# Prefix heads alternated with the first own heads, one score product, output products one slot later, place beside the next product, first tiles normalised one ahead

## The chip, the cores and the metric

The kernel runs on all eight cores of one Trainium2 chip, without communication between them. The metric is the device time of the slowest core in microseconds (us). TensorE (PE) multiplies matrices, ScalarE (ACT) evaluates functions and copies, VectorE (DVE) does elementwise work and scans, GpSimd (POOL) issues the casting and indirect DMAs, SyncE (SP) issues the others. Each engine takes its instructions strictly in the written order and waits at semaphores.

## The reference, cut to what matters

```python
def _L0_attn_ref(x, Wq, Wk, Wv, Wo, norm_w):      # B, N, D = 4, 4096, 2048; H = 16; E = 128; CHUNK = 64
    q = jax.nn.silu(x @ Wq.T)
    f = jax.nn.sigmoid(x @ Wk.T)
    log_f = jax.nn.log_sigmoid(f)
    v = x @ Wv.T
    # per head and chunk: A = cumsum(log_f), k = 1 - exp(log_f)
    #   scores = tril((q*exp(A)) @ (k*exp(-A)).T); o = scores @ v + (q*exp(A)) @ S
    #   S = exp(A_last) * S + (k*exp(A_last - A)).T @ v
    o = chunked_gla(q, v, log_f).reshape(b, n, d)
    return rmsnorm(o, norm_w) @ Wo.T
...
x = x + _L0_attn_ref(_layernorm(x), ...)
x = x + _L0_ffn_ref(_layernorm(x), ...)   # 8 experts, top 2 of a softmax gate, and one shared expert
```

## The kernel before

**Division.** A core owns half a sequence: 2,048 tokens, in four quarters of 512. Ahead of them it runs a prefix of 384 tokens (the end of the other half, or zeroes), whose only purpose is the state of each head at the start of the owned half. All weights come from memory as float32 and are cast to bf16 by POOL's DMAs.

**Slots.** The attention part is a loop over NG = 80 slots `g`; `q, h = g // 16, g % 16`. Slots 0 to 15 are the prefix heads, 16 to 79 the heads of quarters 1 to 4. PE's slot `g` (`pe_program`, line 451) issues: the k product of slot g+1 (16 matmuls, 384 or 512 columns), the sum of squares `pe_ss` of slot g-1, the transposes of kd (kT), the score product (owned quarters only, lines 484 and 486, one 64-wide and one 128-wide matmul for each of four tiles of 128 tokens), the first half of q of slot g+1, the state update u = kT x v (line 497), the second half of q, then in even slots the v product of two heads (line 378), in slots h = 2, 5, 8, 11 the transposes of a normalised x tile of the next quarter (`pe_ln`), in slot h = 0 of quarters 2 to 4 the whole output product with Wo of the quarter before (`pe_wo_block`: 16 products of 16 matmuls), then the output product of the slot (lines 515 and 517: scores x v, and Sp x qt), and in h = 1 to 3 the rest of the routing of the quarter before (`pe_left`).

**ACT's slot** (line 768): ob and sq of slot g-1 (`act_ob`, from the output product), tanh of k (`act_th1`), copy of kT, two gate functions of slot g+1 (`act_gates`), four Sp (state times G), tanh of q, copy of v, and the parts of the layer norm.

**DVE's slot** (line 1079): the mask product (scb, line 1092), the gates of slot g+1 (lines 872, 873), the state (four dependent products, line 918), then `dve_chain` of slot g+1: the scan over 1,040 columns (line 882), G (892 to 894), kd (899); then qq and qt (924, 930). In slots h = 1, 4, 7, 10 the statistics come first and the normalisation last. In `dve_wo_block`, `dve_place` (the computation of a token's row in xs) follows the fourth product of a tile. In h = 1 to 3 `dve_left` comes last in the slot.

**Banks.** k, q, v, ln, Wo, x2, gate and rank products take three PSUM banks in turn (`take`, line 314 and on): each waits until the product three takes before it is read.

**Loads.** POOL keeps two wk, two wq and one wv buffer filled, each load waiting for the product that frees its buffer; wk and wv are loaded for the prefix heads and again for quarter 1. The sixteen rows of Wo are loaded in quarter 1. SP waits for the 17th k product and then issues 40 DMAs of zeroes (0.5 MB each) to xs. Every engine but DVE waits at the start for the constants and for the loads of nw and gw (`d_cst`).

**Expert part.** `pe_ffn` (line 543): shared expert on the first 1,024 tokens, eight experts with 640 places each, shared expert on the rest, then the mix.

## Time and profile before

| | us |
|---|---|
| median of 3 runs | 2697.24 (2696.95 to 2824.03) |
| the profiled execution | 2698.84 |
| its span, slowest core (1) | 2697.3 |
| spans of the other cores | 2684.6 to 2697.0 |
| PE busy | 2440.7 (90%) |
| DVE busy | 1055.4 (39%) |
| ACT busy | 713.3 (26%) |

Busy time is the union of an engine's instructions; a busy PE can still run at half clock, so the granted clock (1.00 is 2.4 GHz, 0.50 is 1.2 GHz) is to be read with it. A share of busy time is an average over stages; the stages here are the start (to 38.56 us), the prefix (to 192.50), quarter 1 (to 494.29), quarters 2 to 4 with the output block of the quarter before in each (to 1441.43) and the expert part.

### The profile page before, as it was taken

To read this page: it belongs to the slowest core of one execution; us is meant where nothing else is said; L and a number is where in the kernel's file an instruction comes from. 1 tells how busy PE (TensorE), PEld (TensorE's weight loads), DVE (VectorE), ACT (ScalarE), POOL (GpSimd) and SP (SyncE) were. 2 spreads that over 40 slices of the span, in tenths; PEclk is the share of its full clock that TensorE was granted. 3 is DMA by queue.
4 is the path that set the end of the run, shared out by engine and by line. 5 is a ranking of instruction groups with operands and counts; after the bars stand their busy time and mean duration, and the time that the engine had idled before them with its cause. 6 is when DMAs were issued, how large, how long until landed. Compare 5 with 4: busy or idle time off the path is not lost.

```text
span 2697.3 us, 44412 instructions; the slowest of 8 cores (2684.6 to 2697.3 us)
## 1 busy us (share of the span) xinstructions
PE 2440.7 (90%) x16048; PEld 1453.4 (54%) x16048; DVE 1055.4 (39%) x2094; ACT 713.3 (26%) x1354; POOL 341.5 (13%) x571
## 2 busy tenths in 40 slices
PE   4678677988899899989988999999999999999976
PEld 3455444545564555545644447666675676665432
DVE  4555334565654655555553131211211111111356
ACT  2434333234541554234422101111111112111000
POOL 1111011011110211011111101101111011011220
PEclk9889888999999999999989999999999999999988
DMA  6779999667764876568689779697797897989987
GB/s 125 133 133 203 217 221 160 137 188 141 135 116 141 184 123 116 126 169 154 109 166 250 192 213 171 144 177 161 148 186 161 154 179 154 187 164 230 225 290 263
DMA packets 114876, 461.77 MB, mean 171 GB/s; under 512 B 12880, under 2 KB 12896, under 8 KB 104416
## 3 DMA queue, kind: packets, MB, share of 16 engines
q0 software_dynamic: 81248, 295.25, 62.3%
q1 hardware_dynamic: 33408, 163.59, 17.5%
q8 instruction: 137, 2.24, 0.3%
q14 instruction: 83, 0.68, 0.1%
HBM read 611.39 MB, written 109.05 MB: 267 GB/s over the span
## 4 chain that ended last, share of the span: by engine, by line
PE 71%; DMA 13%; DVE 9%; issue 4%; ACT 2%; DVEq 0%; SPq 0%; POOL 0%; ACTq 0%; POOLq 0%
PE ps L573 25%; PE ps L600 13%; PE ps L378 10%; PE ps L386 8%; PE ps L352 5%; DMA wv<-wv_t 5%; PE ps L363 4%; DVE FW L882 3%; DMA out<-acc 3%; DMA out<-y 2%; PE ps L538 1%; DVE Tt L918 1%; DMA xb<-x_own 1%; PE ps L484 1%; DMA gg<-eo,idx 1%
## 5 line engine op out<-in xcount | busy, mean ns | idle before, releaser
L573 PE MATMUL ps<-xg,wr 128*128 128x320 bf16 x4096 | 557.7, 299 | 0.0
L573 PEld LDWEIGHTS ps<-xg,wr 128*128 128x128 bf16 x4096 | 400.8, 98 | 156.9
L352 PE MATMUL ps<-xT,wk 128*128 128x512 bf16 (+1 forms) x1280 | 296.2, 388 | 39.4 <-DVE qt L930 36.3
L378 PE MATMUL ps<-wv,xT 128*128 128x256 bf16 x2432 | 297.5, 287 | 23.2 <-DMA wv<-wv_t 21.2
L378 PEld LDWEIGHTS ps<-wv,xT 128*128 128x128 bf16 x2432 | 248.6, 103 | 73.0 <-issue 26.8
L600 PE MATMUL ps<-wr,gb 128*128 128x512 bf16 x1280 | 277.6, 379 | 1.0 <-DVE gb L1138 1.0
L830 ACT ACTIVATE sil<-ps 128x320 bf16<-128x320 f32 (+1 forms) x160 | 75.0, 469 | 706.3 <-PE ps L573 643.0
L1138 DVE TENSOR_TENSOR gb<-sil,ps 128x320 bf16<-128x320 bf16 x128 | 62.4, 488 | 492.3 <-PE ps L573 492.3
L1281 POOL DMA_DIRECT2D wr<-w_t x240 | 127.4, 544 | 965.4 <-PE ps L573 564.4
L363 PE MATMUL ps<-xT,wq 128*128 128x512 bf16 x1024 | 242.0, 379 | 0.0
L386 PE MATMUL ps<-wo,ob 128*128 128x512 bf16 x1024 | 227.3, 381 | 0.5
L352 PEld LDWEIGHTS ps<-xT,wk 128*128 128x128 bf16 x1280 | 126.6, 102 | 178.7 <-issue 69.6
L600 PEld LDWEIGHTS ps<-wr,gb 128*128 128x128 bf16 x1280 | 125.1, 98 | 150.2 <-issue 1.3
L882 DVE TENSOR_TENSOR_SCAN FW<-AB,rst 128x1040 f32<-128x1040 f32 x80 | 185.5, 2318 | 0.1
L386 PEld LDWEIGHTS ps<-wo,ob 128*128 128x128 bf16 x1024 | 98.8, 98 | 116.9 <-issue 3.5
L1092 DVE TENSOR_TENSOR scb<-ps,mask 128x512 bf16<-128x512 f32 x64 | 44.2, 690 | 253.1 <-PE ps L486 253.1
L1168 DVE CAST eos<-ps 128x512 bf16<-128x512 f32 x80 | 55.3, 692 | 221.9 <-PE ps L600 221.9
L363 PEld LDWEIGHTS ps<-xT,wq 128*128 128x128 bf16 x1024 | 93.2, 98 | 90.6
L600 PE MATMUL ps<-wr,g 128*128 128x512 bf16 x512 | 118.9, 396 | 22.1 <-DVE y L1180 12.1
L791 ACT ACTIVATE Sp<-Tt,G 128x128 bf16<-128x128 f32 x192 | 76.8, 401 | 161.6 <-DVE Tt L918 155.5
L573 PE MATMUL ps<-s3x,wr 128*128 128x512 bf16 x512 | 113.4, 385 | 4.1 <-DVE g L1138 4.1
L573 PE MATMUL ps<-s0x,wr 128*128 128x512 bf16 x512 | 114.1, 386 | 3.2 <-DMA s0x<-x2d 3.2
(143 smaller groups left out, 2346.0 us busy)
## 6 DMA issues: line engine op xcount, KB each, us to landing
wr<-w_t POOLq DMA_DIRECT2D x240, 512.0 KB, 21.8
wv<-wv_t POOLq DMA_DIRECT2D x80, 512.0 KB, 9.0
wk<-wk_t POOLq DMA_DIRECT2D x80, 512.0 KB, 9.6
wq<-wq_t POOLq DMA_DIRECT2D x64, 512.0 KB, 7.4
xs<-x2T SPq DMA_DIRECT2D x40, 512.0 KB, 50.1
y1d<-y SPq DMA_DIRECT2D x20, 1024.0 KB, 3.9
xst<-xs SPq DMA_DIRECT2D x40, 512.0 KB, 16.6
eo<-eos SPq DMA_DIRECT2D x40, 512.0 KB, 3.3
```

Of the source, the lines that this page charges most:

```text
L352: ins = t.matmul(self.ps[:, b, 0:w], self.wk[g % 2][:, k * 128:(k + 1) * 128], self.xT[q % 2][:, k, 0:w], start=(k == 0), stop=(k == 15))
L363: ins = t.matmul(self.ps[:, b, :], self.wq[g % 2][:, k * 128:(k + 1) * 128], self.xT[q % 2][:, k, :], start=(k == 0), stop=(k == 15))
L378: ins = t.matmul(self.ps[:, b, (i % 2) * 256:(i % 2 + 1) * 256], self.xT[q % 2][:, k, i * 128:(i + 1) * 128], self.wv[:, k * 256:(k + 1) * ...
L386: ins = t.matmul(self.ps[:, b, :], self.ob[:, f, tt * 128:(tt + 1) * 128], self.wo[:, f, dg * 512:(dg + 1) * 512], start=(f == 0), stop=(f ...
L573: ins = t.matmul(ps[:, bk, 0:w], self.wr[c % NRING][:, k * 128:(k + 1) * 128], rhs, start=(k == 0), stop=(k == 15))
L600: ins = t.matmul(ps[:, bk, :], lhs, self.wr[c % NRING][:, dg * 512:(dg + 1) * 512], start=(ic == 0), stop=(ic == 7))
L791: a.mul(self.Sp[:, i * 128:(i + 1) * 128], src, self.G[:, g % 2, i:i + 1]).then_inc(self.a_sp, 1)
L830: a.activation(self.sil[n % 2][:, 0:w], self.ps[:, self.bank[0, b, ic, s], 0:w], AF.Silu).then_inc(self.a_sil, 1)
L882: v.tensor_tensor_scan(self.FW[:, :], self.AB[:, :], self.rst[:, :], 0.0, OP.mult, OP.add).then_inc(self.v_scan, 1)
L1138: v.tensor_tensor(dst, self.sil[n % 2][:, 0:w], self.ps[:, self.bank[1, b, ic, s], 0:w], OP.mult).then_inc(self.v_g, 1)
L1168: v.tensor_copy(self.eos[m % 2][:, dg * 512:(dg + 1) * 512], self.ps[:, self.bank["y", b, tt, dg], :]).then_inc(self.v_eo, 1)
L1281: p.dma_start(self.wr[c % NRING][:, :], src).then_inc(self.d_wr[c % NRING], 16)
```

## The change

- Slots are ordered by a list `QH`: the first 32 alternate prefix head h and head h of quarter 1, the others stand as before. wk and wv are loaded once for the two. The prefix has its own transposed x (`xpT`) and v (`vp`). `VAT` says in which slot which v product is made: in quarter slots with even h and prefix slots with odd h.
- The score product is one matmul of 128 x 128 per tile. What was an untouched zero block of bank 3 now gets numbers; the scan is started with 2^-32 (`SMALL`) instead of 1, and the mask, G and a new tile Gs carry 2^64 (`BACK`), so that masked entries stay finite. `dve_chain` has one small operation more (Gs), which waits for G.
- The output product of slot g-1 (`pe_o`) is issued in slot g, behind the k product of slot g+1; `pe_ss` moves behind the second half of q. On ACT, `act_ob` moves behind `act_th1`.
- `pe_ln` and `pe_left` move ahead of the first half of q; `act_ln` and `act_left` behind `act_gates`; `dve_left` ahead of `dve_state`.
- `dve_place` moves ahead of the fourth Wo product's sum.
- At the start: the constants are made first and cleared memory later; statistics of a tile run ahead of the norm of the one before (`dve_stats0`, `dve_norm0`, `act_rs0`); the prefix tiles and the four tiles of quarter 1 are all normalised before slot 0, with v(0,0) and v(1,0); PE waits for d_cst only before the first Wo product.
- SP issues its zeroes in fives, each behind a k product (from the 4th on, every third), and loads its first two x tiles after the last prefix head.

```diff
+QH = [(g % 2, g // 2) for g in range(32)] + [(g // 16, g % 16) for g in range(32, NG)]
...
+    def pe_o(self, t, g):
+
+        q, h = QH[g]
+        vt = self.v_of(q, h // 2)
+        vc = (h % 2) * 128
+        t.wait_ge(self.v_mask, own(g))
+        t.wait_ge(self.a_sp, 4 * own(g))
+        if own(g) > 1:
+            t.wait_ge(self.a_sq, own(g) - 1)
...
+        self.pe_v(t, 0, 0)
         self.pe_k(t, 0)
-        for g in range(NG):
-            q, h = g // 16, g % 16
-            J = g // 2
+        for i in range(4):
+            self.pe_ln(t, 1, i, self.xp[3 + i])
+        self.pe_v(t, 1, 0)
+        for g, (q, h) in enumerate(QH):
...
             if g + 1 < NG:
                 self.pe_k(t, g + 1)
-            if g > 16:
-                self.pe_ss(t, g - 1)
+            if g and QH[g - 1][0]:
+                self.pe_o(t, g - 1)
...
                 for i in range(4):
                     c = i * 128
-                    t.matmul(ps[0:64, 3, c:c + 64], self.kd[:, c:c + 64],
-                             self.qt[g % 2][:, c:c + 64], start=True, stop=True)
-                    ins = t.matmul(ps[:, 3, c + 64:c + 128], self.kd[:, c:c + 128],
-                                   self.qt[g % 2][:, c + 64:c + 128], start=True, stop=True)
+                    ins = t.matmul(ps[:, 3, c:c + 128], self.kd[:, c:c + 128],
+                                   qt[:, c:c + 128], start=True, stop=True)
                 ins.then_inc(self.t_sc, 1)
-            if 16 <= g + 1 < NG:
+            if h in (2, 5, 8, 11) and 0 < q < 4:
+                self.pe_ln(t, q + 1, h // 3, self.xb)
+            if q >= 2 and 1 <= h <= 3:
+                self.pe_left(t, q - 1, h, self.take)
+            if nextq:
                 self.pe_q(t, g + 1, 0)
...
+        self.act_rs0(a, 0)
+        self.act_rs0(a, 1)
+        self.act_ln(a, 0, 0)
+        self.act_rs0(a, 2)
+        self.act_ln(a, 0, 1)
+        self.act_ln(a, 0, 2)
+        self.act_rs0(a, 3)
+        self.act_v(a, 0, 0)
+        self.act_rs0(a, 4)
+        self.act_rs0(a, 5)
+        self.act_th1(a, 0)
+        a.wait_ge(self.v_cst, 2)
+        self.act_gates(a, 0)
+        self.act_rs0(a, 6)
+        for i in range(4):
+            self.act_ln(a, 1, i)
+        self.act_v(a, 1, 0)
...
-            if g > 16:
-                self.act_ob(a, g - 1)
             if g + 1 < NG:
                 self.act_th1(a, g + 1)
+            if g and QH[g - 1][0]:
+                self.act_ob(a, g - 1)
...
+        v.wait_ge(self.v_G, g + 1)
+        v.tensor_scalar(self.Gs[:, g % 2, 0:nt], Gt[:, 0:nt], BACK, None, OP.mult)
...
+                if dg == 3 and tt >= 2:
+                    self.dve_place(v, n - 2)
                 v.wait_ge(self.t_wo, m)
...
-                if dg == 3 and tt >= 2:
-                    self.dve_place(v, n - 2)
...
             if g + 1 < NG:
                 self.dve_gates(v, g + 1)
+            if q >= 2 and 1 <= h <= 3:
+                self.dve_left(v, q - 1, h)
             self.dve_state(v, g)
...
+        if i >= 2:
+            p.wait_ge(self.t_k, 2 * (i - 2) + 2 if i - 2 < 16 else i - 2 + 17)
+        p.dma_start(self.wk[i % 2][:, :], self.wk_t[i % 16, :, :]).then_inc(self.d_wk[i % 2], 16)
...
         s.wait_ge(self.v_cst, 2)
+        for i in range(SLOTS // 128):
+            if i % 5 == 0:
+                s.wait_ge(self.t_k, 3 * (i // 5) + 4)
+            s.dma_start(self.xs[i * 128:(i + 1) * 128, :], self.x2T[:, :]).then_inc(self.d_zero, 16)
+
+        s.wait_ge(self.t_u, 31)
         self.sp_x(s, 0)
         self.sp_x(s, 1)
-        s.wait_ge(self.t_k, 17)
-        for i in range(SLOTS // 128):
-            s.dma_start(self.xs[i * 128:(i + 1) * 128, :], self.x2T[:, :]).then_inc(self.d_zero, 16)
```

## Rows read from the trace of the kernel before

**Rows 1.** Windows by stage: length, busy (x instructions) by engine, PEclk, DMA, GB/s.

```profile
38.56:192.50 153.94, 113.17 (x794) 78.44 (x795) 81.39 (x171) 56.19 (x104) 20.77 (x39) 0.88 0.71 123
192.50:494.29 301.79, 241.05 (x1637) 147.39 (x1636) 136.37 (x264) 114.19 (x222) 37.40 (x70) 0.90 1.01 197
600.81:804.20 203.39, 185.89 (x1374) 116.88 (x1373) 117.16 (x253) 98.44 (x193) 28.47 (x50) 0.97 0.75 131
1441.43:2697.00 1255.57, 1215.94 (x7607) 716.20 (x7604) 291.60 (x433) 169.70 (x294) 164.96 (x264) 0.98 0.85 191
```

**Rows 2.** DMA queues, whole span: kind: packets, MB, share of 16 engines.

```profile
q0 software_dynamic: 81248, 295.25, 62.3%
q1 hardware_dynamic: 33408, 163.59, 17.5%
```

**Rows 3.** Waits, whole span: who waits <- for what: us in total, times, longest.

```profile
PE ps L352 <- DVE qt L930: 36.3, 10, 4.3
PE ps L378 <- DMA wv<-wv_t: 21.2, 8, 6.6
PE ps L395 <- DVE cnt L976: 13.5, 8, 1.7
PE ps L395 <- DVE qt L930: 10.3, 3, 3.4
```

**Rows 4.** Chain of work, longest pieces, quarter 2: start, us, what.

```profile
719.10 6.99 PE ps L378 x64
...
751.36 6.99 PE ps L378 x64
777.78 6.99 PE ps L378 x64
```

**Rows 5.** Timeline of one slot without v, quarter 4: start, us, instruction [idle before].

```profile
1264.06 3.62 PE L352 MATMUL ps<-xT,wk 128*128 128x512 bf16 x16
1264.96 0.59 ACT L699 ACTIVATE sq<-ps 128x512 bf16<-128x512 f32 x1
1268.38 0.58 ACT L778 COPY kT<-ps 128x512 bf16<-128x512 bf16 x1
1270.46 0.42 DVE L873 TENSOR_SCALAR AB<-AB 128x512 f32<-128x512 f32 x1
1270.69 0.39 PE L497 MATMUL ps<-v,kT 128*128 128x128 bf16 x4
1271.39 0.35 DVE L918 SCALAR_TENSOR_TENSOR Tt<-T,G,ps 128x128 f32<-128x128 f32 x1 [0.51 <-PE ps L497]
1273.08 2.32 DVE L882 TENSOR_TENSOR_SCAN FW<-AB,rst 128x1040 f32<-128x1040 f32 x1
1275.88 0.69 DVE L899 TENSOR_TENSOR kd<-FW 128x512 bf16<-128x512 f32 x1
1277.42 0.69 DVE L930 TENSOR_TENSOR qt<-ps,FW 128x512 bf16<-128x512 f32 x1 [0.24 <-DVE ps L924]
1278.37 0.19 PE L484 MATMUL ps<-qt,kd 128*64 128x64 bf16 x1 [0.59 <-DVE qt L930]
```

**Rows 6.** Timeline of the start.

```profile
9.63 2.47 DVE L855 BATCH_NORM_STATS2 st<-xp 128x6 f32<-128x512 bf16 x4
21.89 1.28 ACT L639 ACT_TABLE_LOAD   x1 [21.89 <-DMA gw<-gw_t]
32.63 5.57 ACT L649 COPY xT<-ps 128x1024 bf16<-128x1024 bf16 x6
38.56 8.20 PE L378 MATMUL ps<-wv,xT 128*128 128x256 bf16 x48 [1.94 <-ACT xT L649]
```

**Rows 7.** Instruction groups: shapes xcount | busy us, mean ns | idle before.

```profile
L484 PE MATMUL ps<-qt,kd 128*64 128x64 bf16 x256 | 55.1, 215 | 13.8 <-DVE qt L930 13.8
L474 PE MATMUL ps<-iden,kd 128*128 128x128 bf16 x304 | 30.4, 220 | 23.7 <-DVE kd L899 23.7
```

**Rows 8.** Timeline, quarter 2: the k product behind a slot with ln.

```profile
741.24 4.99 PE L352 MATMUL ps<-xT,wk 128*128 128x512 bf16 x16 [4.26 <-DVE qt L930]
```

More of the change, by code:

```diff
@@ L25 @@
 FAR = 65536.0
+SMALL = 2.0 ** -32
+BACK = 2.0 ** 64
 SB0 = 16512
@@ L49, with w_index, v_index @@
 MIXES = ((0,), (1,), (2,), (3, 4), (5,), (6,), (7, 8), (9,))
+QH = [(g % 2, g // 2) for g in range(32)] + [(g // 16, g % 16) for g in range(32, NG)]
+ON, PO, PH, TC = [], [], [], []
+_at = {}
+_on = _tc = 0
+for _g, (_q, _h) in enumerate(QH):
+    PO.append(_at.get("own"))
+    PH.append(_at.get(_h))
+    TC.append(_tc)
+    _tc += 4 if _q else 3
+    if _q:
+        _on += 1
+        _at["own"] = _g
+    ON.append(_on)
+    _at[_h] = _g
+VU = [(0, 0), (1, 0)]
+VAT = {}
+for _g, (_q, _h) in enumerate(QH):
+    _u = None
+    if _q == 0 and _h % 2 == 1 and _h < 15:
+        _u = (0, _h // 2 + 1)
+    elif _q and _h % 2 == 0 and _h < 14:
+        _u = (_q, _h // 2 + 1)
+    elif 0 < _q < 4 and _h == 14:
+        _u = (_q + 1, 0)
+    if _u:
+        VAT[_g] = _u
+        VU.append(_u)
+VN = {u: i for i, u in enumerate(VU)}
 def t_count(g, n):
-    return 3 * min(g, 16) + 4 * max(g - 16, 0) + n + 1
+    return TC[g] + n + 1
 def own(g):
-    return g - 15
+    return ON[g]
+def w_index(g):
+    return g // 2 if g < 32 else g - 16
+def v_index(q, j):
+    return j if q < 2 else (q - 1) * 8 + j
 def wo_count(q, tt, dg):
@@ L187, in __init__ @@
         self.d_cst = sem("d_cst")
-        self.d_xp = [sem("d_xp%d" % i) for i in range(3)]
+        self.d_xp = [sem("d_xp%d" % i) for i in range(7)]
         self.d_xb = sem("d_xb")
@@ L417, in pe_wo_block @@
         t.wait_ge(self.d_wo, 256)
+        t.wait_ge(self.d_cst, 32)
         t.wait_ge(self.a_sq, 16 * q)
@@ L680, in act_th1 @@
     def act_th1(self, a, g):
-        w = 512 if g >= 16 else 384
+        w = 512 if QH[g][0] else 384
         a.wait_ge(self.t_k, g + 1)
-        if g > 16:
+        if g and own(g - 1):
             a.wait_ge(self.v_qq, own(g - 1))
@@ L780, in act_program @@
                 self.act_gates(a, g + 1)
+            if h in (2, 5, 8, 11) and 0 < q < 4:
+                self.act_ln(a, q + 1, h // 3)
+            if q >= 2 and 1 <= h <= 3:
+                self.act_left(a, q - 1, h)
             if q:
-                a.wait_ge(self.v_G, g + 1)
-                a.wait_ge(self.v_T, t_count(g - 16, (3 if g < 32 else 4) - 1))
-                if g > 16:
-                    a.wait_ge(self.t_o, own(g - 1))
+                a.wait_ge(self.v_kd, g + 1)
+                a.wait_ge(self.v_T, t_count(PH[g], 3 if QH[PH[g]][0] else 2))
+                if own(g) > 1:
+                    a.wait_ge(self.t_o, own(g) - 1)
                 for i in range(4):
@@ L867, in dve_gates @@
     def dve_gates(self, v, g):
[L868 removed]
+        nt = 4 if QH[g][0] else 3
         v.wait_ge(self.a_w, g + 1)
@@ L875, in dve_chain @@
     def dve_chain(self, v, g):
-        q, h = g // 16, g % 16
+        q, h = QH[g]
         nt = 4 if q else 3
         v.wait_ge(self.v_f2, g + 1)
-        if g > 16:
+        if g and own(g - 1):
             v.wait_ge(self.v_qt, own(g - 1))
@@ L887, in dve_chain @@
         end = self.part(self.FW, 520 + 64, [[65, nt]])
-        if g >= 18:
+        if g >= 2 and own(g - 2):
             v.wait_ge(self.a_sp, 4 * own(g - 2))
@@ L891, in dve_chain @@
             v.wait_ge(self.v_G, g)
-        v.tensor_tensor(Gt[:, 0:1], self.ql[:, q % 2, h:h + 1], first[:, 0:1], OP.mult)
-        v.tensor_tensor(Gt[:, 1:nt], end[:, 0:nt - 1], first[:, 1:nt], OP.mult)
+        v.scalar_tensor_tensor(Gt[:, 0:1], self.ql[:, q % 2, h:h + 1], BACK, first[:, 0:1], OP.mult, OP.mult)
+        v.scalar_tensor_tensor(Gt[:, 1:nt], end[:, 0:nt - 1], BACK, first[:, 1:nt], OP.mult, OP.mult)
         v.tensor_copy(self.ql[:, (q + 1) % 2, h:h + 1], end[:, nt - 1:nt]).then_inc(self.v_G, 1)
+        v.wait_ge(self.v_G, g + 1)
+        v.tensor_scalar(self.Gs[:, g % 2, 0:nt], Gt[:, 0:nt], BACK, None, OP.mult)
         if g:
             v.wait_ge(self.t_kT, g)
-        if g > 16:
+        if g and own(g - 1):
             v.wait_ge(self.t_sc, own(g - 1))
@@ L906, in dve_state @@
         v.wait_ge(self.v_G, g + 1)
-        if g >= 16:
-            v.wait_ge(self.v_T, t_count(g - 16, (3 if g < 32 else 4) - 1))
-        if g > 16:
+        if q:
+            v.wait_ge(self.v_T, t_count(PH[g], 3 if QH[PH[g]][0] else 2))
+        if g and own(g - 1):
             v.wait_ge(self.a_sp, 4 * own(g - 1))
@@ L1076, in dve_program @@
-        v.wait_ge(self.v_cst, 3)
+        self.dve_consts(v)
+        self.dve_stats0(v, 0)
+        self.dve_stats0(v, 1)
+        self.dve_norm0(v, 0)
+        self.dve_stats0(v, 2)
+        self.dve_norm0(v, 1)
+        self.dve_norm0(v, 2)
+        self.dve_clear(v)
+        v.wait_ge(self.v_cst, 2)
+        self.dve_stats0(v, 3)
+        self.dve_stats0(v, 4)
+        self.dve_norm0(v, 3)
+        self.dve_stats0(v, 5)
+        self.dve_norm0(v, 4)
+        self.dve_stats0(v, 6)
+        self.dve_norm0(v, 5)
@@ L1077, in dve_program @@
+        self.dve_norm0(v, 6)
         self.dve_gates(v, 0)
         self.dve_chain(v, 0)
-        for g in range(NG):
-            q, h = g // 16, g % 16
-            if h in (1, 4, 7, 10) and q < 4:
+        for g, (q, h) in enumerate(QH):
+            if h in (1, 4, 7, 10) and 0 < q < 4:
                 L = ln_index(q + 1, h // 3)
-                v.wait_ge(self.d_xb, 16 * (L - 2))
+                v.wait_ge(self.d_xb, 16 * (L - 6))
                 v.wait_ge(self.v_xn1, L)
```

290 lines of the change are left out of this document (145 added, 145 removed).

## The prediction

> **What bounds the kernel now.** I read the busy time by stage first [rows 1], then the DMA queues [rows 2], then what the TensorE waited for [rows 3], then instructions in order of time [rows 4 to 6]. The reader is to see three regimes. From 1441.43 us on (the expert part, 1255.57 us) TensorE is busy 1215.94 us at clock 0.98 [rows 1]; the change touches nothing there. From 38.56 to 192.50 us the sixteen prefix heads run: 9.6 us each, TensorE busy 74%, DMA 0.71, clock 0.88, so a chain of dependences paces them. From 192.50 to 494.29 us the sixteen own heads of quarter 1 run: 18.9 us each against 14.5 us in quarter 2 (203.39 us from the v product of head 2 to that of the next quarter's head 0: 14 slots without the output block), and the DMA share is 1.01 [rows 1]: this stage is bound by transfers, 20 MB of zeroes for xs beside the weights. Later, heads cost little more than TensorE's work.
>
> The sum is made against the profiled execution (2698.84 us, span 2697.3); the median is 2697.24, so the two are taken as equal.
>
> **Step 1, the start.** Before, ACT waits for the gw load until 21.89 us [rows 6] because ACT and PE wait for d_cst; the first v product starts at 38.56 us [rows 1, 6], k of slot 1 at about 49. The change takes that wait away, clears memory later, and keeps a statistics ahead of each normalisation. Three prefix tiles: statistics 2.75 us each (four of 2.47 us in all [rows 6], and their sum 0.26) from the landing of the first, about 10 us (estimate: before, they ran from 9.63 us without waiting); norms at about 16, 21 and 22 us, first v product at about 26 us, and v (8.2 us, mostly at the low clock [rows 6]) and k bring TensorE to about 37 us. But four own tiles are now also normalised ahead of slot 0: DVE clears (some 7 us of memsets, moved) and then needs about 3.6 us a tile, statistics and norm, to about 45 us, and ACT does its eight copies (six took 5.57 us [rows 6]) only after the gates of head 0 and the last of the inverse deviations (43.8 us), so to 52 us; then v(1,0) takes 10 us, mostly at the low clock. Slot 0 starts at about 62 us, 13 us later than before. This is a cost that buys the merge. It could be 55 (the copies earlier) to 70.
>
> **Step 2, the merged prefix.** Prefix and own heads of quarter 1 alternate, so 16 loads of wk and 8 of wv (16 MB) are made once instead of twice. The software queue moved 295.25 MB in 62.3% of 2697.3 us, 0.176 MB per us; the hardware queue 0.347 [rows 2]. A pair (prefix head, own head) now needs 2.1 MB of weights, 11.9 us, xb 0.75 us, and up to 1.75 MB of zeroes, 5.0 us: 17.7 us. TensorE work of a pair: k 3.47 (16 at 0.217 [rows 5]) and for 384 columns 2.6; q 3.46; v half of 6.99 [rows 4] and half of 5.2; small products 1.7; with ln 17.4 us in all. So neither is far from the other, and the chain of DVE and ACT decides. From [rows 5]: the state starts 0.70 us after u, the scan 1.69 after that (1.24 for the three tiles of a prefix head), kd 2.80 after the scan, qt 1.54 after kd and the score product 0.95 after qt. The new Gs product adds a dependent small operation before kd, 0.24 us by the gap in front of qt. The tile kd is read by TensorE 0.94 us after it starts. Four kinds of slot step, u to u:
> prefix to own without v: score product starts 7.45 us after u, next u 0.3 later, plus 0.4 for gates held behind ob on ACT: 8.15 (TensorE alone 5.1);
> prefix to own with v: TensorE 10.3;
> own to prefix without v: the mask and the gates go ahead of the state on DVE, 1.65 instead of 0.70 after u, then kT and half of q: 9.15 (TensorE alone 6.0);
> own to prefix with v: TensorE 13.0.
> Two pairs hold one of each: 40.6 us, eight times 325 us. Statistics and norms of the next quarter (2.7 us and a norm on DVE, table loads of 1.28 us [rows 6]), and ln in own slots: 15 us; lost clock 5 us; one v less at the end: -2.4. From u of slot 0 (67.9) to u of slot 32, 343 us; slot 32 begins some 6 us before its u, at 405 us. Before it began at 494.29 [rows 1]. Step 1 and 2 together: -89 us. The floor is TensorE alone, some 61 us less (275 us of work, ln and ends beside it); the ceiling keeps the idle of the stage before, 301.79 minus 241.05 = 61 us [rows 1], on top.
>
> **Step 3, one score product.** Before, eight matmuls in two shapes followed each other every 0.14 us without overlap; the first shape alone was busy 55.1 us [rows 7], both 107 us for 64 heads. Transposes of the same 128 columns are busy 100 ns each, waits behind them included [rows 7], and a quarter of a 0.217 us product of 512 columns back to back: 0.24 us a head instead of 1.13, so -0.9 us of TensorE per head. The masked block holds numbers now, kept finite by the factors SMALL and BACK, and the old clearing of bank 3 goes. The mask product stays 0.69 us.
>
> **Step 4, output product one slot later.** It no longer waits for Sp (0.58 us per short slot). But ob is now behind the tanh of k on ACT and ahead of the kT copy. Worked through one quiet short slot, with the end of k's issue (its start and 16 times 0.217) as zero, from [rows 5]: before, the kT copy was at 0.86 us, the second DVE gate product 2.08 later and 0.34 long, the state at 3.87, behind u. Now ob takes that place for 0.58 us and sq (0.59 us, overlapped a little) follows, the kT copy comes at 1.93 and DVE's gates end at 4.35. Now the state starts at 4.35, the scan 6.04, kd 9.08 (with the 0.24), kT on TensorE 10.02, qt 10.62, the score product 11.57. TensorE, whose slot got shorter, has finished k and o of the next slot at 8.86: it waits 1.16 us for kd and 1.32 us for qt. A pair has 23.45 us of TensorE work where it had 25.25; with 2.5 + 0.16 us of waits it takes 26.1 us, where it took 26.42 (751.36 to 777.78 [rows 4]). So nearly all of the 1.8 us from step 3 turns into a wait for DVE: -0.3 us a pair. If the chain hid, it would be -3.
>
> **Step 5, ln moved ahead of q.** Where ln stood in a short slot, k of the next slot needed the bank of q and waited 4.3 us for qt (10 times, 36.3 us [rows 3]), and then ran at the low clock: 16 matmuls in 4.99 us instead of 3.62 [rows 8]. Now the bank that k takes is that of the first ln. The pair at 719.10 took 32.26 us [rows 4] and will take 27.7 (26.1, less than 1 us of ln, 1.3 us of table load on ACT now on the chain); the other one likewise. With the third head's place on DVE ahead of the state (+2.4 us, clock 1) the pair sequence of a quarter comes to 190 us against 203.39 [rows 1]; I take -11 for quarters 2 and 3, with 2 us for clock, and 0 for quarter 4, which has no ln.
>
> **Step 6, block with the output weights, and the rest of it.** place beside the next product frees the rank bank: x2 waited 1.7 us eight times, 13.5 us [rows 3]; DVE has 2.6 us of slack there. In the slot after, gate, x2 and q need four banks of three, and q waits for the copy of the gate logits, which DVE does after the gates: about 3.5 us, where x2 waited 3.4 for qt [rows 3]. The stretch from the block's start to the v product of head 2 ends 2 us earlier for that, 0.9 for the score product, 3.4 for place, less ln before v (0.95) and lost clock: -3.9, -3.9, -4.8, and -2.5 for the last. No DMA is added: SP's two x loads move behind the prefix (t_u 31), 2 MB, 6 us of transfer, with some 30 us before DVE reads them; zeroes go out in fives from slot 3 on, each behind a wait for k, so that SP blocks nothing else.
>
> Sum: -89 - 22 - 15 = -126; 2697 - 126 = 2571 us.
>
> **A rule weighed.** [Rows 1] show 0.98 of full clock with TensorE busy 97% over the expert part, which all eight cores run at once. The Trainium skill ("TensorE: Matmul & The Clock Gate", section "Seeing it yourself") states that once three cores of a die run dense matmuls the clock goes to 13/16. By that rule the 1,140 us of matmuls outside the expert part would take 263 us more, and this change, which packs them, would lose; the trace disagrees with it.
>
> **Rivals.**
> TensorE-bound: the chain of DVE hides everywhere. 61 us less in the merge and 2.5 us less in 18 pairs: 2465 us. Against it: DVE is in strict order and state, scan, kd, qt already pace short slots.
> Transfers still pace the merge: +61 us, 2632 us. For it: v waited 21.2 us for wv [rows 3]; against it, 17.7 us of transfers in 21.3 us.
> Waits of 2.5 us drop the clock in each quiet pair: a fall cost 1.4 us after 4.26 us of idleness [rows 8]; 18 pairs, +30 us, 2601 us. Waits of 0.6 us dropped nothing.
> Slower than before: TensorE stays at 1.2 GHz through the merge, since it idles in every second slot. Its 275 us would become 550, so slot 32 begins at 612 us: 2778 us. Before, the clock was 0.88 to 0.90 in these stages [rows 1], so a quarter of the time at the low level. It decides for slower once more than 126 us are lost, 46% of the merge's matmul time.
> A clock of 13/16 in dense stages, from the rows a scale on 1,140 us of matmuls, 60 us of it under waits: +200 us, 2771 us. [Rows 1] never show it in undisturbed stretches.
>
> **Chances.** Forecast 0.70 (its own range 2535 to 2605), TensorE-bound 0.10, transfers 0.08, clock falls in pairs 0.08, slower by low clock 0.03, 13/16 0.01. Range 2515 to 2635: it takes in the transfers and the clock falls, and leaves out the bare end of the first rival and the two slow ones, 0.14, and the tails of the others. A change of 2% (2643 or 2751 us) is what the measurement can tell: faster 0.93, same 0.03, slower 0.04.
>
> **What would show it.** Right: k of slot 1 starts near 62 us, the first product after the merge near 405 us, DMA share about 0.8 between, pairs of 26 us in quarter 4 with waits for kd and qt of 1.2 and 1.3 us, score product 0.24 us, no wait of k for qt of 4 us. Wrong: if TensorE waits for wk, wq or wv in the merge; if the merge takes less than 300 or more than 370 us; if quiet pairs are at 23.5 or above 27 us.

## The result and the profile after

The changed kernel takes 2623.18 us (median of 4 runs, 2619.89 to 2905.99) against 2697.32 us for the kernel before beside it: a ratio of 0.9722, 95% interval 0.9699 to 0.9744. It is faster by 74 us, where 126 us were forecast; the forecast of 2571 us is 52 us short, and the range of 2515 to 2635 us holds the time. Here and below, ratios leave out executions in which cores were slowed by a lower granted clock, which is why a ratio can differ from the quotient of its medians.

Busy time by stage of the kernel after (core 5, span 2619.3 us), with the columns of [rows 1]: the merge, from k of slot 1 to the v product of slot 32; quarter 2 from the v product of head 2 to that of the next head 0, as in [rows 1]; the expert part.

```profile
59.95:425.51 365.56, 307.39 (x2222) 196.99 (x2221) 213.84 (x448) 152.08 (x304) 39.63 (x75) 0.96 0.87 169
525.04:722.41 197.37, 177.31 (x1284) 110.31 (x1283) 116.64 (x243) 94.48 (x187) 28.52 (x50) 0.95 0.80 134
1363.80:2619.30 1255.50, 1217.74 (x7604) 716.44 (x7604) 290.04 (x424) 168.43 (x291) 161.40 (x262) 0.99 0.85 191
```

The expert part takes 1255.50 us where it took 1255.57. Quarter 2's stretch fell from 203.39 to 197.37 us, and its clock from 0.97 to 0.95. The software DMA queue of the kernel after, against [rows 2]:

```profile
q0 software_dynamic: 76640, 278.47, 60.7%
```

295.25 minus 278.47 is 16.8 MB, the weights no longer loaded twice. TensorE's waits over the whole span:

```profile
PE ps L550 <- DVE kd L981: 64.4, 41, 3.3
PE ps L561 <- DVE qt L1012: 38.2, 34, 1.3
PE ps L639 <- DMA s0x<-x2d: 9.3, 2, 6.8
PE ps L408 <- DVE qt L1012: 8.9, 8, 3.3
PE ps L419 <- DVE lg L1031: 8.8, 3, 2.9
```

Of [rows 3], k's wait for qt (36.3 us), v's for wv and x2's for cnt are gone or small. In their place stand kd (kT's matmul L550, 23.7 us before [rows 7]) and qt (the score product L561, 13.8 before [rows 7]): together 102.6 us against 37.5. TensorE has less to do and waits more for the same VectorE chain.

Where the 74 us came from is told by the starts of the v products (L434) in the chain that ended last. The first row is slot 32, which follows the merge; the second and third are the head 2 and the head 0 products around quarter 2's stretch; the next is head 2 of quarter 3; the last five are quiet pairs of quarter 4:

```profile
425.51 7.01 PE ps L434 x64
525.04 7.01 PE ps L434 x64
...
722.41 7.01 PE ps L434 x64
821.68 7.01 PE ps L434 x64
...
1145.33 7.01 PE ps L434 x64
1173.17 7.01 PE ps L434 x64
1201.08 7.01 PE ps L434 x64
1227.19 7.01 PE ps L434 x64
1254.98 7.01 PE ps L434 x64
```

The same products of before started at 503.67, 600.81, 804.20 and 901.27 us. This table is the account by stage:

| to | before, at | after, at | gained in this stage | forecast |
|---|---|---|---|---|
| v product of slot 32 | 503.67 | 425.51 | 78.2 | 89 |
| v product, quarter 3, head 0 | 804.20 | 722.41 | 3.6 | 14.9 |
| v product, quarter 4, head 0 | 1104.60 | 1015.95 | 6.9 | 14.9 |
| last block with Wo | 1375.29 | 1295.27 | -8.6 | 4.8 |
| expert part | 1491.00 | 1416.66 | -5.7 | 2.5 |

(1491.00 and 1416.66 are the first long piece of the chain in the expert part.) The sum is 74.4 us. The stages are short of the forecast by 11, 11, 8, 13 and 8 us. So the start and the merge alone bring more than the whole gain: behind them 37 us were forecast, and 4 us were lost. Quarter 4 has become slower than it was: its quiet pairs take 27.84, 27.91, 26.11 and 27.79 us where each took 26.42. That is no accident of one core: on all eight, the third of these pairs takes 26.1 us and the others 27.8 to 28.0.

One quiet short slot (the one ahead of the next v product) shows why. Timeline of the kernel after, quarter 4: start, us, instruction, idle before in brackets. Behind it stand two windows of 2 us with the columns of [rows 1], whose last three are PEclk, DMA share and GB/s.

```profile
1165.76 0.38 PE L550 MATMUL ps<-iden,kd 128*128 128x128 bf16 x4 [1.15 <-DVE kd L981]
1166.76 0.68 ACT L769 ACTIVATE ob<-ps,nw 128x512 bf16<-128x512 f32 x1
1167.34 0.38 PE L561 MATMUL ps<-qt,kd 128*128 128x128 bf16 x4 [1.20 <-DVE qt L1012]
1167.57 3.42 PE L419 MATMUL ps<-xT,wq 128*128 128x512 bf16 x8
1167.81 0.60 ACT L858 COPY kT<-ps 128x512 bf16<-128x512 bf16 x1
```

```profile
1166.00:1168.00 2.00, 0.80 (x9) 0.51 (x7) 0.91 (x3) 1.73 (x4) 0.00 (x0) 0.94 0.92 145
1168.00:1170.00 2.00, 2.00 (x7) 0.67 (x5) 1.03 (x3) 1.74 (x4) 0.00 (x0) 0.50 1.04 207
```

TensorE waits 1.15 us for kd and 1.20 us for qt, as forecast (1.16 and 1.32), with four small transposes between. Then the clock falls from 0.94 to 0.50 (1.2 GHz), and eight q matmuls take 3.42 us instead of 1.89. And ACT makes ob, sq and only then the copy of kT, at 1167.81, though kT's transposes had ended at 1166.14.

What this costs in all is seen in the groups of the k and q products, before (first two rows) and after (name, busy us, mean ns, idle before):

```profile
L352 PE MATMUL ps<-xT,wk 128*128 128x512 bf16 x1024 | 252.2, 403 | 39.2 <-DVE qt L930 36.3 <-DMA wk<-wk_t 1.9 <-ACT xT L649 0.7
L363 PE MATMUL ps<-xT,wq 128*128 128x512 bf16 x1024 | 242.0, 379 | 0.0
L408 PE MATMUL ps<-xT,wk 128*128 128x512 bf16 x1024 | 233.0, 381 | 4.1 <-DVE qt L1012 3.3 <-DVE y L1114 0.6
L419 PE MATMUL ps<-xT,wq 128*128 128x512 bf16 x1024 | 272.5, 414 | 11.3 <-DVE lg L1031 8.8 <-ACT th L758 1.8 <-ACT xT L722 0.7
```

The k products lost 19 us of low clock, as step 5 wanted, but the same number of q products took 30 us more: the low clock moved from k to q, and grew by 11 us.

### The profile page after: what moved, and what is told of

It reads as the page before. It is cut to its first block, busy times and chain, and to the rows that moved or that the text cites. A ratio compares the mean times of both kernels' runs of the same rounds, so it can differ in the third digit from the quotient of the medians.

```text
span 2619.3 us, 44072 instructions; the slowest of 8 cores (2609.2 to 2619.3 us)
## 1 busy us (share of the span) xinstructions
PE 2396.3 (91%) x15792; PEld 1423.7 (54%) x15792; DVE 1072.8 (41%) x2173; ACT 700.2 (27%) x1348; POOL 319.3 (12%) x539
## 3 DMA queue, kind: packets, MB, share of 16 engines
q0 software_dynamic: 76640, 278.47, 60.7%
## 4 chain that ended last, share of the span: by engine, by line
PE 68%; DVE 11%; DMA 8%; issue 6%; ACT 5%; DVEq 1%; SPq 0%; ACTq 0%; POOL 0%; POOLq 0%
PE ps L639 25%; PE ps L666 13%; PE ps L434 9%; PE ps L442 8%; PE ps L408 5%; PE ps L419 5%; DVE FW L962 4%; DMA out<-acc 3%; DMA out<-y 2%; DVE Tt L1000 2%; PE ps L604 1%; DVE ps L1006 1%; DVE qt L1012 1%; DMA xp<-x_own 1%; ACT AB L747 1%
## 5 line engine op out<-in xcount | busy, mean ns | idle before, releaser
L419 PE MATMUL ps<-xT,wq 128*128 128x512 bf16 x1024 | 272.5, 414 | 11.3 <-DVE lg L1031 8.8
L1248 DVE TENSOR_TENSOR gb<-sil,ps 128x320 bf16<-128x320 bf16 x128 | 62.5, 488 | 492.3 <-PE ps L639 492.3
L434 PE MATMUL ps<-wv,xT 128*128 128x256 bf16 x2048 | 235.5, 277 | 2.4 <-ACT xT L722 2.4
L408 PE MATMUL ps<-xT,wk 128*128 128x512 bf16 x1024 | 233.0, 381 | 4.1 <-DVE qt L1012 3.3
L434 PEld LDWEIGHTS ps<-wv,xT 128*128 128x128 bf16 x2048 | 201.7, 100 | 28.7 <-issue 2.5
L419 PEld LDWEIGHTS ps<-xT,wq 128*128 128x128 bf16 x1024 | 100.8, 104 | 121.6 <-issue 44.4
L408 PEld LDWEIGHTS ps<-xT,wk 128*128 128x128 bf16 x1024 | 97.9, 98 | 113.7 <-issue 7.4
L928 ACT CAST eos<-ps 128x512 bf16<-128x512 f32 x80 | 46.9, 587 | 217.4 <-PE ps L666 217.4
L758 ACT ACTIVATE th<-ps 128x512 bf16<-128x512 f32 (+1 forms) x80 | 46.1, 577 | 214.0 <-DVE ps L1006 114.6
```

Of the source, the lines that this page charges most:

```text
L408: ins = t.matmul(self.ps[:, b, 0:w], self.wk[i % 2][:, k * 128:(k + 1) * 128], self.x_of(q)[:, k, 0:w], start=(k == 0), stop=(k == 15))
L419: ins = t.matmul(self.ps[:, b, :], self.wq[i % 2][:, k * 128:(k + 1) * 128], self.xT[q % 2][:, k, :], start=(k == 0), stop=(k == 15))
L434: ins = t.matmul(self.ps[:, b, (i % 2) * 256:(i % 2 + 1) * 256], self.x_of(q)[:, k, i * 128:(i + 1) * 128], self.wv[:, k * 256:(k + 1) * 2 ...
L1248: v.tensor_tensor(dst, self.sil[n % 2][:, 0:w], self.ps[:, self.bank[1, b, ic, s], 0:w], OP.mult).then_inc(self.v_g, 1)
```

## The experiments

Two theories stood against each other. **A:** the short slots are set by the chain ob, kT copy, gates, state, scan, kd, qt over ACT and DVE, and the missing 52 us are a few microseconds at places of this chain, with the clock falls that its waits bring. **B:** what is left is TensorE's own work, transfers or memory traffic, so shorter chains free nothing.

### ob behind the gates

```diff
-            if g and QH[g - 1][0]:
-                self.act_ob(a, g - 1)
             a.wait_ge(self.t_kT, g + 1)
...
             if g + 1 < NG:
                 self.act_gates(a, g + 1)
+            if g and QH[g - 1][0]:
+                self.act_ob(a, g - 1)
```

> The changed kernel with ob and sq of the slot before moved behind the gates on ACT. Theory A (the chain of ACT and DVE sets the short slots; ob and sq, 1.07 us, stand in it ahead of the kT copy): the waits for kd and qt in a quiet pair of quarter 4 fall from 1.15 to 1.6 and 1.1 to 1.2 us to about 0.5 and 1.1 us, pairs of 27.8 us fall to 25.4 to 26, and some 25 short slots and the merge gain together 20 to 45 us: 2580 to 2603 us. Theory B (the waits come from DVE's own sequence from the state on, ACT's order is hidden): less than 5 us.

Measured: 2591.34 us, ratio 0.9608 (0.9585 to 0.9631), 32 us less than the changed kernel. In quarter 4 the chain's v products (first fence), and the waits over the span (second):

```profile
1123.41 7.01 PE ps L434 x64
1148.72 7.01 PE ps L434 x64
1174.23 7.01 PE ps L434 x64
```

```profile
PE ps L550 <- DVE kd L981: 54.6, 41, 3.2
PE ps L561 <- DVE qt L1012: 38.8, 34, 1.2
```

Pairs of 25.31 and 25.51 us: less than before (26.42) and than after (26.11 at best). The pair behind them takes 27.03 us (to 1201.26), so falls of the clock have become fewer but not gone. The merge gained too: the v product of slot 32 starts at 417.50 us on this core 6, where the changed kernel has 421.68; over the eight cores it is 3 to 8 us earlier. Theory A. The wait for kd was 62.5 us on the same core of the changed kernel. The wait for qt hardly moves, since qt follows kd by a fixed distance while TensorE has only four transposes to do between them.

### Gs behind kd

```diff
-        v.wait_ge(self.v_G, g + 1)
-        v.tensor_scalar(self.Gs[:, g % 2, 0:nt], Gt[:, 0:nt], BACK, None, OP.mult)
...
                         self.halves(self.FW, 1, 779, nt), OP.subtract).then_inc(self.v_kd, 1)
+        if q:
+            v.wait_ge(self.v_G, g + 1)
+            v.tensor_scalar(self.Gs[:, g % 2, 0:nt], Gt[:, 0:nt], BACK, None, OP.mult)
```

(In the prefix slots, which don't use it, Gs is left out altogether, and ACT's Sp products now wait for qt instead of kd.)

> The changed kernel with the Gs product of DVE behind kd, and only in slots with an output. Theory A (every 0.24 us in front of kd is on the path of short slots, and falls of the clock hang on the length of the wait): 0.25 us in some 40 slots, 10 us, and up to 10 us more where the clock no longer falls: 2603 to 2613 us. Theory B (TensorE's work is the bound and DVE is waited for by chance): no more than 2 us.

Measured: 2605.5 us, ratio 0.9659 (0.9635 to 0.9682), 17 us less. The wait for kd fell from 62.6 us on the same core 4 of the changed kernel (64.4 on its slowest core) to 47.5 us:

```profile
PE ps L550 <- DVE kd L979: 47.5, 37, 2.8
```

What one tiny operation in front of kd costs can be read in one slot: with Gs (0.17 us long) kd starts 0.42 us after the copy of ql (1220.14 to 1220.56 us), without it 0.10 (1220.19 to 1220.29), and qt 1.96 against 1.70 us after it. A quiet pair without a fall takes 25.84 us instead of 26.11, 0.27 less. The rest of the 17 us is falls that no longer come (on core 4 two of four quiet pairs have one, where three had) and the merge, whose end is 1 to 10 us earlier on each core.

### left at the end of its slot again

```diff
             if h in (2, 5, 8, 11) and 0 < q < 4:
                 self.pe_ln(t, q + 1, h // 3, self.xb)
-            if q >= 2 and 1 <= h <= 3:
-                self.pe_left(t, q - 1, h, self.take)
...
             if h == 0 and q >= 2:
                 self.pe_wo_block(t, q - 1)
+            if q >= 2 and 1 <= h <= 3:
+                self.pe_left(t, q - 1, h, self.take)
```

(and the same for ACT and DVE.)

> The changed kernel with the rest of the routing (pe_left, act_left, dve_left) at the end of the slot again, as before the change. Theory A (its move ahead of q and of the state is what made the stretch from the k product after the output block to the v product of head 2 31.75 us long instead of 25.94): about 4 to 6 us in each of three quarters, and 1 to 2 us in the pair after it: 12 to 24 us faster, 2599 to 2611 us. Theory B (the stretch got longer by the ln transposes that now stand in it, and by table loads): less than 4 us.

Measured: 2611.88 us, ratio 0.9678 (0.9641 to 0.9716), 11 us less than the changed kernel, though the intervals overlap. In the profile of core 2, quarter 3, v of head 0 to v of head 2:

```profile
713.71 7.01 PE ps L434 x64
809.18 7.02 PE ps L434 x64
```

95.47 us against 99.27 (821.68 minus 722.41) in the changed kernel and 97.07 before. On the same core 2 the changed kernel takes 99.30 us (720.45 to 819.75). The move of left cost 3.8 us a quarter, a little under the 4 to 6 expected. The changed kernel's own timeline shows how (quarter 3, the slot ahead of the v product of head 2, TensorE):

```profile
815.10 0.57 PE L460 MATMUL ps<-gw,x2T 128*128 128x8 bf16 x16 [2.67 <-ACT xT L722]
816.01 3.57 PE L419 MATMUL ps<-xT,wq 128*128 128x512 bf16 x8 [0.35 <-ACT xT L722]
```

The small gate product now stands ahead of q and waits 2.67 us for ACT, and q behind it runs at the low clock. At the end of the slot left waits too (5.61 us for qt once, in this experiment), but behind u and q, on which DVE and ACT work meanwhile.

### Filling products against the clock's fall

```diff
+            if q >= 2 and h % 2 == 0:
+                for i in range(12):
+                    t.matmul(ps[:, 7, 128:256], self.iden[:, :], self.iden[:, :], start=True,
+                             stop=True, skip_group_check=True)
             t.wait_ge(self.v_kd, g + 1)
```

(and once more ahead of the wait for qt.) The added products disturb the sums of squares of the same bank, so the norm's factor has other values here; nothing is left out.

> The changed kernel with 24 more matmuls of 128 columns into an unused part of bank 7 in each even slot of quarters 2 to 4: 12 ahead of the transposes of kd, 12 ahead of the score product, where TensorE waits 1.2 to 1.6 and 1.2 us (0.67 us each at full clock). They compute nothing that is used. Theory A (in pairs of 27.8 us the clock falls because TensorE stands nearly idle for 2.7 us, and that costs 1.7 us): the clock stays up, pairs of 27.8 us fall to about 26.2 us, in all some 10 to 20 us faster although work was added. Theory B (the extra 1.7 us of those pairs is a longer chain, the low clock is only seen beside it): the same time, or up to 5 us slower.

Measured: 2605.06 us, ratio 0.966 (0.9641 to 0.9679), 18 us less, by work added. The chain in quarter 4:

```profile
1138.42 7.01 PE ps L434 x64
1164.53 7.01 PE ps L434 x64
1190.98 7.01 PE ps L434 x64
```

26.11 and 26.45 us, and the two behind them 26.10 and 26.14: the very 26.1 of the forecast, once the clock doesn't fall. So the pairs of 27.8 us are 26.1 and one fall. (The falls in the merge, where nothing was added, are not in the 18 us.)

### The score product in two shapes again

```diff
-                    ins = t.matmul(ps[:, 3, c:c + 128], self.kd[:, c:c + 128],
-                                   qt[:, c:c + 128], start=True, stop=True)
+                    t.matmul(ps[0:64, 3, c:c + 64], self.kd[:, c:c + 64],
+                             qt[:, c:c + 64], start=True, stop=True)
+                    ins = t.matmul(ps[:, 3, c + 64:c + 128], self.kd[:, c:c + 128],
+                                   qt[:, c + 64:c + 128], start=True, stop=True)
```

> The changed kernel with the score product in two matmuls per tile again (the clearing of bank 3 is back at the start). If TensorE were the bound everywhere, 0.9 us in each of 64 slots would come back: 58 us slower, 2681 us. Theory A (in short slots TensorE waits for DVE, so only slots with a v product lose, and the wait in front of it is refilled): 20 to 40 us slower, 2643 to 2663 us.

Measured: 2646.24 us, ratio 0.9782 (0.9764 to 0.9799), 0.6% or 16 us above the changed kernel by the ratios. 0.9 us a head in 64 heads would be 58 us. Quiet pairs of quarter 4:

```profile
1164.25 7.01 PE ps L434 x64
1191.14 7.01 PE ps L434 x64
1218.37 7.01 PE ps L434 x64
```

These are 26.89 and 27.23 us (core 0), 0.8 to 1.1 us over a pair without a fall, with 1.8 us more work. But the four quiet pairs together take 109.3 us on core 5, where the changed kernel takes 109.65 there: the added work took the place of the waits, and of two of the three falls. On core 5 the kernel is 14.4 us late at the v product of slot 32 (439.86 against 425.51), which is the whole 0.9 us of 16 heads; quarters 2 and 3 add 3.4 and 7.1, quarter 4 and the tail give 3.0 and 3.2 back. So step 3's saving reached the end in full in the merge, and by some 7 us of 43 in the 48 heads behind it. The 16 us are less than theory A's 20 to 40.

### Three parts alone, in the kernel before

Zeroes in fives from the fourth k product on:

```diff
-        s.wait_ge(self.t_k, 17)
         for i in range(SLOTS // 128):
+            if i % 5 == 0:
+                s.wait_ge(self.t_k, 3 * (i // 5) + 4)
```

> The kernel before with one part of the change alone: the zeroes for xs go out in fives, from the 4th k product on every third, instead of all 40 behind the 17th. Theory A (quarter 1 was bound by transfers of 21 MB of zeroes beside the weights, while the prefix stage left 29% of the DMA engines free): 24 of the 60 us of zero transfers move into slack, quarter 1 shortens from 302 to 240 to 265 us, 2635 to 2665 us; so a large part of the gain of the merge is to be had without it. Theory B (what the merge gained is the filling of the idle slots of the prefix chain): less than 15 us, 2682 us or more.

Measured: 2682.01 us, ratio 0.9912 (0.9891 to 0.9934), a gain of 0.9% or 24 us. That lies between the theories (32 to 62 us, or less than 15). The prefix and the stage after it, with the columns of [rows 1]:

```profile
38.56:192.50 153.94, 110.70 (x765) 75.94 (x763) 77.16 (x163) 54.41 (x100) 19.70 (x37) 0.87 0.93 182
192.50:480.86 288.36, 246.92 (x1684) 151.61 (x1711) 146.88 (x285) 120.04 (x235) 40.45 (x75) 0.92 1.01 179
```

The DMA share of the prefix rose from 0.71 to 0.93, and v of slot 32 started at 480.86 us (core 2), where before it had started at 500.50 on the same core and at 503.67 on the slowest: 20 to 23 us. Behind the prefix the DMA share is 1.01 still, so transfers bind that stage with its zeroes thinned out too. Of the 78 us of the merge, the paced zeroes alone would have brought some 20.

place ahead of the fourth Wo product's sum (`dve_place` before `v.wait_ge(self.t_wo, m)` in place of after the sum):

> The kernel before with dve_place ahead of the fourth product of a tile alone. The step of the prediction: eight waits of 1.7 us of the x2 transposes for the rank bank go, 13.5 us faster, 2684 us. Rival: what follows waits for DVE anyway (statistics, xn), less than 4 us.

Measured: 2691.15 us, ratio 0.9954 (0.9936 to 0.9972), 12 us by the ratio, near the 13.5 expected. From the v product of head 0 to that of head 2 in quarter 3 it takes 93.7 us (804.23 to 897.94) where it took 97.1: 3.4 us a block, just as forecast.

ln ahead of q, on PE and ACT:

```diff
+            if h in (2, 5, 8, 11) and q < 4:
+                self.pe_ln(t, q + 1, h // 3, self.xb)
             if 16 <= g + 1 < NG:
                 self.pe_q(t, g + 1, 0)
```

> The kernel before with the ln transposes ahead of the first half of q alone (and their copies behind the gates on ACT). The step of the prediction: seven to ten waits of 3.3 to 4.3 us for the bank of q and the low clock behind them (1.4 us each) go, in quarters 2 and 3 about 6 us for each of four pairs, in quarter 1 hidden behind transfers in part: 20 to 40 us faster, 2657 to 2677 us. Rival: the wait moves to kd and qt as in the changed kernel, and the gain is under 10 us.

Measured: 2677.1 us, ratio 0.99 (0.9882 to 0.9917), a gain of 1.0% or 27 us. The chain in quarter 2 (L378 is v):

```profile
654.40 6.99 PE ps L378 x64
682.07 6.99 PE ps L378 x64
708.49 6.99 PE ps L378 x64
735.95 6.99 PE ps L378 x64
```

The last pair, at 708.49, runs from head 10 to head 12 like the one that took 32.26 us at 719.10 [rows 4]; it takes 27.46, and the forecast had 27.7. The one at 654.40 also has ln now and takes 27.67, the one between, without ln, 26.42. Quarter 2's stretch from the v product of head 2 to that of the next head 0 takes 192.91 us (595.89 to 788.80) against 203.39: 10.5 us, where step 5 had 11.

### The two chain edits together, and more

ob later and Gs later in one kernel:

> Both edits of the two runs before this at once: the copy ob goes behind the gate functions on ScalarE, and the scaling Gs goes behind the kd subtraction on VectorE. Theory A (the chain G, kd, kT, qt of a short slot sets its length, and each of the two edits takes work out of it) expects about 32 + 17 = 49 us less than the changed kernel if the two savings lie on different stretches, so 2575 us; where they shorten the same wait, TensorE's wait for kd in the short slots, less: some 2582. Theory B (what is left is TensorE's own work) expects no more than the first edit alone, 2591.

Measured: 2567.78 us, ratio 0.9501 (0.9476 to 0.9527). That is 55 us less than the changed kernel by the medians and 60 by the ratios, where the two alone sum to 49; what made the sum larger than its parts was not looked into.

With left at the end of its slot as well:

> The run beside it (ob later, Gs later), and the left part of the output block at the end of its slot again as in the kernel before. Theory A (left ahead of q makes the q products of slots 33 to 35 wait for the logits copy and fall to the low clock) expects another 10 to 12 us less than the run beside it, as the edit gave alone. Theory B (with the two other edits ScalarE is early enough, so left's place no longer matters) expects within 3 us of it.

Measured: 2564.08 us, ratio 0.9487 (0.9459 to 0.9514). 3.7 us less than without it, inside the interval: whether left's place still matters here isn't settled. Here is TensorE in both slots of a quiet pair of this kernel, quarter 4, and two windows, each a whole pair (columns: window, length and PE busy, clock, DMA, GB/s):

```profile
1166.07 0.39 PE L550 MATMUL ps<-iden,kd 128*128 128x128 bf16 x4
...
1176.08 0.38 PE L561 MATMUL ps<-qt,kd 128*128 128x128 bf16 x4 [1.23 <-DVE qt L1013]
```

```profile
1155.32:1180.39 25.07, 23.71 (x179) 1.00 0.72 127
1180.39:1205.30 24.91, 23.57 (x179) 1.00 0.74 126
```

The slot behind the v product (1166.07) doesn't wait at all; the other keeps 1.23 us for qt and the clock stays. A pair takes 24.91 to 25.07 us with TensorE busy 23.6 to 23.7: of the 2.5 us of wait that the forecast left in a pair, 1.3 are left. On cores 3 and 7 one other quiet pair takes 27.1 us, so a fall can still come.

The filling products on top, here without start and stop flags, so that they add to unused columns and disturb nothing:

```diff
+                    t.matmul(ps[:, 7, 128:256], self.iden[:, :], self.iden[:, :], start=False,
+                             stop=False, skip_group_check=True)
```

on ob and Gs:

> Ob later and Gs later, and 24 matmuls of 128 columns into unused columns of a bank in the even slots of quarters two to four, 12 ahead of the wait for kd and 12 ahead of that for qt; here they add to what stands there, so no other result is touched. Theory A (part of the time left is the clock's fall after those two waits, 17 us in the changed kernel) expects the granted clock to stay near full and a pair of heads near 25.2 us throughout: 5 to 12 us less than without them. Theory B (with the shorter waits the clock no longer falls) expects the added products to cost up to 24 x 0.06 = 1.4 us a pair where the waits are shorter than the filling, some 5 to 15 us more.

Measured: ratio 0.9501 (0.9467 to 0.9536), the same as without them (0.9501). Neither theory's time came (5 to 12 us less, or 5 to 15 more); of theory B it is the first half, that there was little left for the filling to mend, that fits. And on all three edits:

> All four edits: ob later, Gs later, left at the end of its slot, and the filling products. If the gains add, about 2555 to 2560 us; the run with left but without the filling says what the filling is worth here. Theory B (one thing, the short slots' chain, was behind all of them) expects no less than the best of the other three.

Measured: 2560.56 us, ratio 0.9467 (0.944 to 0.9495): less than without the filling by 3.5 us by the medians and by 5 by the ratios, which the intervals can't tell from nothing. So the filling that gave 18 us in the changed kernel gives no gain that these runs can show once the waits are shorter. The kernel to keep is the one with ob and Gs later and left back, 5.1% faster than before and 2.4% faster than the changed one (0.9487 over 0.9722), with no work added.

## Why the prediction was right, and what it mis-sized

The way of the change and the bounds were right, and so was the largest term, the merge. But 2623 us is outside the 2535 to 2605 us that the forecast gave itself with a chance of 0.70; the whole range held the time because it had room for the rival with clock falls, and that rival came. One of the prediction's own signs of being wrong came too: quiet pairs above 27 us. And the stages behind the merge, in which steps 3 to 6 were to bring 37 us, came out 4 us longer.

**Step 1, the start: right.** Slot 0 was to start at 62 us; k of slot 1 starts at 59.78 us, and the first v product at 24.80 (forecast 26).

**Step 2, the merge: mechanism right, TensorE's busy time mis-sized.** From u of slot 0 to u of slot 32 it was to take 343 us; it took 357.3 (66.05 to 423.32). Of the forecast's 343, 282 were TensorE's work and 5 the low clock, which leaves 56 of waits. Measured in the same stretch, TensorE was busy 299.86 us and waited 57.4, so the waits were right and the busy time was 13 us too small. The granted clock was 0.96, which is 8% of the time at half speed, 29 us, in which up to 15 us are lost. At their full-clock times (1.89 us for eight q matmuls, 7.15 and 5.40 us for a v product) the q and v products of the stretch would have been busy 159 us, and were busy 169: 10 us of low clock in these two alone, where 5 were forecast. The rest of the 13 us was not traced. The rival "transfers still pace the merge" did not come: the DMA share was 0.87 (forecast 0.8), and TensorE has no wait for wk, wq or wv there. The waits were no floor either. With ob and Gs later the v product of slot 32 starts 8 to 20 us earlier, core by core (412.87 against 421.68 us on core 6).

**Step 3, one score product: right behind the merge, too cautious in it.** On the timeline q starts 0.23 us after it (forecast 0.24), and in the short slots the time went where the forecast sent it, into a wait for DVE. The two-shape run shows how much reached the end: 16 us of 58, nearly all of it in the merge.

**Step 4, ob one slot later: right in its working, incomplete in its consequence.** The waits of 1.15 and 1.20 us in the order worked out, 26.11 us where no fall came (forecast 26.1). What failed is the 0.08 given to the rival "waits of 2.5 us drop the clock in each quiet pair". It came in three of the four pairs shown, on every core, at 1.7 us each, just its price (30 us over 18 pairs); in quarters 2 to 4 the filling puts it at 18 us. A quiet pair was to become 0.3 us shorter, and became 1 us longer on average. The evidence for the 0.08 was one row on either side, a fall after 4.26 us [rows 8] and none after 0.59 [rows 5], and the case between them, 2.35 us in two pieces, was put with the harmless one.

**Step 5, ln ahead of q: right in itself, the clock behind it mis-sized.** Alone, it brought 27 us, of which some 21 in quarters 2 and 3 (22 forecast), and pairs of 27.46 and 27.67. In the changed kernel the pairs with ln take 27.4 (four of six), 28.7 and 30.4 us. The wait of k for qt is not the reason: of its 8.9 us (L408) 5.6 are in the merge and 3.3 in quarter 4, and none in quarters 2 and 3. In the pair of 30.4 us (582.98 to 613.38) TensorE waits 1.42 us for kd and 1.16 for qt, and behind them the sixteen transposes of ln take 1.86 us instead of 1.05 and eight q matmuls 3.62 instead of 1.89. The forecast had 2 us for the clock in the two quarters.

**Step 6, place right, left wrong.** place alone gives 3.4 us a block, as forecast. For left the forecast took a trade of about equal waits, 3.5 us for 3.4, and counted a gain from the score product on top. Measured, v of head 0 to v of head 2 went from 97.07 to 99.27 us where it was to go to 92 or 93. The failed step is the one that said only which wait ends and how long, and not what is behind it on TensorE: the old wait was at the end of a slot, the new ones (L419 for lg, L460 for xT) stand ahead of q and u, for which ACT and DVE wait in turn, and q runs at the low clock after them. With left back, 3.8 us a quarter come back.

**The tail: missed.** The last stage was to get 2.5 us shorter, with place's 3.4 in it, and got 5.7 longer. Two terms stand at nothing in the forecast. TensorE waits 9.3 us in all for s0x, the first operand of the expert part, where it waited 3.2. And the first eight Wo products of the last block run longer at the low clock, behind a last slot with waits of 3.27 us for kd and 2.27 for Sp (before and after; without low clock such a piece takes 27.63 us):

```profile
1375.29 29.57 PE ps L386 x128
1295.27 33.23 PE ps L442 x128
```

That is 3.7 us (2.0 to 2.1 on cores 1 and 3), with the granted clock at 0.83 in this piece where it was 0.94. No run tried either by itself.

**The rule weighed: the trace still disagrees.** The expert part shows clock 0.99 with TensorE busy 97% (1217.74 of 1255.50 us), and from 1420 to 2560 us all eight cores show 0.99 or 1.00. The Trainium skill ("TensorE: Matmul & The Clock Gate", section "Seeing it yourself") states 13/16 of the clock in such a load. So dense matmuls on eight cores are not enough for it here. The level itself does exist: in left's experiment cores 4 and 5 show 0.81 from 1100 to 1250 us, beside 0.93 to 0.96 on the other six, which is why that experiment is read on core 2. What brings it is open.

**Summed up:** 52 us are missing. Merge 11, quarters 2 and 3 some 19, quarter 4 some 13, the tail 8. By cause, as far as single runs show them, 18 us are clock falls behind the short waits in quarters 2 to 4 and 11 us are left's place; these two overlap, as the fall behind left is among both. Of the merge's 11, at least 5 are its lower clock; in the tail, 3.7 are low clock and 6 the longer wait for s0x. What is left over was not separated. The 55 us that ob and Gs brought are not the missing 52: the forecast had both operations in its sum (26.1 us a pair), and the gain goes beyond it (24.9).

## What to carry to other kernels

When a change takes work from the busiest engine, list what each other engine does between its input and the operand that this engine waits for, and move everything that nobody waits for (here ob, 0.68 us, and Gs, 0.16 to 0.17 us) behind it: two such moves were worth 55 us. Price a wait by what follows it in the same queue: ahead of a product for which others wait, it costs itself, the others' delay and perhaps the clock, and at the end of a slot it may cost nothing. Where the trace has a fall of the clock after a long wait and none after a short one, a case between them deserves more than a small chance, and a few added matmuls test it.

## What the runs showed of the hardware

- The granted clock fell to 0.50 after two waits of 1.15 and 1.20 us with four 128-column transposes between (1164.61 to 1167.34 us), and eight q matmuls took 3.42 us instead of 1.89. In another pair the same waits (1.15 and 1.15 us, at 1221.51 and 1223.05) brought no fall, on any of the eight cores; why not is open. With one wait of 1.23 us alone none was seen in the slot shown. The Trainium skill ("TensorE: Matmul & The Clock Gate", section "A second HAM failure mode: psum-queue depth-cycling") states for another kernel, which cycled through PSUM banks, that micro-idles between groups of matmuls make the clock alternate between its two levels; the trace agrees.
- 24 added matmuls of 128 columns in a pair kept the clock up and made the changed kernel 18 us faster; where the waits had been shortened to 1.23 us a pair, the same matmuls brought 3.5 us or nothing, neither of them clear of the noise.
- A dependent VectorE operation of 0.17 us put the operation behind it 0.32 us later (0.42 against 0.10 us) and the one after that 0.26: its price is the distance it puts between its neighbours, not its length.
- Moving waits can move the low clock: with the same numbers of k and q products, k's busy time fell from 252.2 to 233.0 us and q's rose from 242.0 to 272.5.
